# Another merged order of two lanes' steps in the second half of a two-layer perceiver

**Profiler page.** The page is one execution under the profiler, slowest core; times in us unless marked ns, Lnnn a source line. Parts: engine busy times, 40 slices in busy tenths (PEclk is TensorE's granted clock), DMA queues, the critical chain, the costliest instruction groups (busy, mean ns, idle before and its releaser), DMA issues.

```text
span 2936.3 us, 94094 instructions
## 1 busy us (share of the span) xinstructions
PE 2370.1 (81%) x35446; PEld 1816.4 (62%) x35479; DVE 1759.2 (60%) x4744; ACT 1198.2 (41%) x3016; POOL 491.7 (17%) x614
## 2 busy tenths in 40 slices
PE   2788888888888888888888878888888888758882
PEld 1566666666666666666666656666666666646661
DVE  4566666666666666666666656655556665445555
ACT  1446555555655555555555542222222222112220
POOL 2111111111111111111111111111111111112220
PEclk9899999999999999999999989999999999889996
DMA  5011111111111111111111140000000000112226
GB/s 194 28 48 52 48 52 43 54 38 48 52 48 52 48 52 34 48 52 48 52 48 52 36 173 17 16 13 16 16 16 16 14 16 13 67 55 67 68 68 193
DMA packets 86060, 152.29 MB, mean 52 GB/s; under 512 B 11224, under 2 KB 39904, under 8 KB 84576
## 3 DMA queue, kind: packets, MB, share of 16 engines
q1 hardware_dynamic: 73136, 117.81, 13.0%
q0 software_dynamic: 6528, 17.87, 1.6%
q10 hardware_dynamic: 6192, 13.38, 1.2%
HBM read 120.40 MB, written 28.62 MB: 51 GB/s over the span
## 4 chain that ended last, share of the span: by engine, by line
issue 50%; PE 25%; DVE 9%; POOL 7%; ACT 4%; DMA 2%; DVEq 2%; SPq 0%; POOLq 0%; ACTq 0%
PE ps L385 16%; POOL mem L469 3%; PE ps L1509 3%; PE ps L1194 2%; POOL x L1066 2%; POOL rstd L1060 2%; PE ps L1146 1%; DVEq L1487 1%; DVE mem L1378 1%; DVE mem L1557 1%; DMA y_tok<-mem 1%; DVE mem L1408 1%; DVE mem L1409 1%; DVE mem L1412 1%; DVE mem L1352 1%
## 5 line engine op out<-in xcount | busy, mean ns | idle before, releaser
L792 ACT ACTIVATE mem<-ps 128x512 f32<-128x512 f32 (+6 forms) x800 | 433.0, 559 | 545.7 <-PE ps L385 265.1
L385 PE MATMUL ps<-mem 128*128 128x256 f16 (+1 forms) x4224 | 554.6, 289 | 124.1 <-DVE mem L1378 79.7
L385 PEld LDWEIGHTS ps<-mem 128*128 128x128 f16 x4224 | 419.4, 103 | 232.3 <-DVE mem L1378 83.2
L385 PE MATMUL ps<-xt,mem 128*128 128x128 f16 x4608 | 281.7, 220 | 29.0 <-DVE xt L1333 29.0
L385 PEld LDWEIGHTS ps<-xt,mem 128*128 128x128 f16 x4608 | 262.5, 98 | 42.3 <-DVE xt L1333 38.8
L842 ACT ACTIVATE mem<-ps,neg_max 128x257 f32<-128x257 f32 x512 | 236.9, 476 | 37.0 <-DVE neg_max L1029 34.1
L469 POOL TENSOR_TENSOR mem<-mem 128x514 f16<-128x514 f32 x136 | 159.6, 1186 | 502.1 <-ACT mem L464 502.1
L1060 POOL TENSOR_TENSOR rstd<-var_eps,neg_half 128x1 f32<-128x1 f32 x128 | 70.1, 548 | 860.5 <-DVE var_eps L896 860.5
L1029 DVE TENSOR_REDUCE neg_max<-ps 128x2 f32<-128x514 f32 x256 | 176.4, 689 | 60.9 <-PE ps L686 60.9
L1509 PE MATMUL ps<-mem 128*128 x576 | 156.6, 396 | 33.7 <-ACT mem L1535 33.1
L686 PE MATMUL ps<-mem 64*128 64x257 f16 x1536 | 133.6, 290 | 49.8 <-ACT mem L842 45.2
(11 more groups left out here) (252 smaller groups left out, 4226.2 us busy)
## 6 DMA issues: line engine op xcount, KB each, us to landing
mem<-in_ctx_t SPq DMA_DIRECT2D x136, 257.0 KB, 3.4
mem<-in_ctx_n SPq DMA_DIRECT2D x136, 256.0 KB, 3.3
mem<-x_sorted SPq DMA_DIRECT2D x74, 128.5 KB, 2.1
mem<-y_pairs SPq DMA_DIRECT2D x32, 256.0 KB, 3.9
mem<-in_experts ACTq DMA_DIRECT2D x7, 768.0 KB, 8.6
x<-in_x_tok SPq DMA_DIRECT2D x34, 128.0 KB, 2.4
x_mid<-x SPq DMA_DIRECT2D x32, 128.0 KB, 1.7
x<-x_mid SPq DMA_DIRECT2D x32, 128.0 KB, 2.0
```

What stands on the lines that cost most here:

```text
L385: last = pe.matmul(dst, a, b, start=i == 0 and j == 0, stop=i == n - 1 and j == 2)
L792: act.activation(dst, src, ACT.Copy).then_inc(*did(done))
```

**Old kernel.**

| what | value |
| --- | --- |
| median of 3 runs | 2940.49 us (2937.81 to 2944.34) |
| the profiled execution's own time | 2938.52 us |
| its span in the profile | 2936.3 us |
| busy over the span: TensorE, VectorE, ScalarE, GpSimd | 2370.1 us (81%), 1759.2 us (60%), 1198.2 us (41%), 491.7 us (17%) |
| in one stretch of 25.60 us of the second half: TensorE, VectorE, ScalarE, GpSimd | 21.28, 15.35, 6.26, 3.81 us |
| granted TensorE clock in that stretch | 0.93 |

**Task.**

```python
x = x + L0_xattn(layernorm(x), ctx);  x = x + L0_attn(layernorm(x));  x = x + L0_ffn(layernorm(x))
x = x + L1_xattn(ctx, layernorm(x))
# second half
xn = layernorm(x)                                     # "5" in the step names
Q, K, V = xn @ W_Q + b_Q, xn @ W_K + b_K, xn @ W_V + b_V   # 16 heads of 64
attn = softmax(Q @ K.T / 8)                           # within a sequence
x = x + (attn @ V) @ W_O + b_O
xn = layernorm(x)                                     # "6" in the step names
scores = softmax(xn @ gate_w.T)                       # 8 experts
top_vals, idx = top_k(scores, 2)
z = (silu(xn @ sw1.T) * (xn @ sw2.T)) @ sw3.T         # shared expert
# third part: rows xn * top_vals, sorted by expert, through the experts; then summed with x + z
```

**Modification.** Three of the five strings of the second half are replaced; GpSimd's and SyncE's stay. No step is added, removed or altered.

```diff
     "second": dict(
-        tensor=("ooyyyoyoyyyyyoyoyo"),
-        scalar=("ooyooyooooyy"),
-        vector=("yyyyooyoyoooooyyoooyooyooooyyoooyyooyoooooooo"),
+        tensor=("oyyyoyyyyoyyooyooy"),
+        scalar=("yooooyooooyy"),
+        vector=("yyyyyyooyooyooooyyoyooyoooooyoyoooooyoooooooo"),
         gpsimd=("yoooo"),
         sync=("o"),
     ),
```

**Forecast.** A closed loop through the landing was taken to bound each slot: 6.63 + 1.32 + 2.69 + 4.05 + 12.67 = 27.36 us, plus 0.6, 28.0. That is 2.4 over 25.58, times 31, about 74 us slower: 3012 us, range 2982 to 3034.

**After the run.** Slower: a run takes 2.2% more time than it did.

The median went from 2942.41 us (four runs) to 3006.93 us (four runs, 3002.78 to 3011.22): ratio of the runs 1.0225, 95% interval 1.0206 to 1.0245 (the two medians alone give 1.0219). That is 64.5 us, or 2.1 us for each of the 31 merges.

The account below looks back on a forecast made before the run.

Parts of the forecast that it names:

- a closed loop: Second-half slot: pair_u, landing, younger xn, products, projection, back to pair_u; 28.0 us a slot against 25.58.
- the landing was hidden in the old order: Old order: younger xn, made after the older rows land, ends 2.27 us before the turn, hidden by the output projection.
- the two products: Loop term on TensorE: the younger tile's first two query/key products, put at 2.69 us.
- the projection: Loop term on TensorE: the older tile's output projection, put at 4.05 us.
- row numbers to xn: Loop term from pair_u's end through the landing of the older rows to the younger xn's end, 6.63 us.
- turn to first product: Loop term on TensorE: from the younger tile's turn to its first query/key product, 1.32 us.
- the rest of the slot: Loop term for the remaining way up to pair_u: 16.68 less 4.01 us, 12.67 us.
- VectorE's bookkeeping: Gate's small steps on VectorE move behind the score maximum, ahead of pair_u; estimated 0.6 us more a slot.
- The strongest way to the other side: Landing early enough, TensorE's 2.53 us wait filled and nothing replacing it: 78 us less, 2862 us; chance of faster 0.06.

**Why the prediction was right, and where its terms were off.**

- **Main cause: the landing of the sorted rows came onto the path.** The new order puts the younger tile's turn and first products ahead of the older tile's output projection. They need xn, and GpSimd makes xn's rstd only after the previous tile's rows have landed. The prediction expected each slot to become a closed loop, from one tile's row numbers through writes, landing, xn, products, projection and gate to the next row numbers, and so a slower kernel. That held: the slot grew from 25.58 to 28.04 us. The runs show that it is the landing. With the wait for it alone moved to SyncE the changed order fell from 3006.93 to 2954.09 us, 53 of the 64.5 us that it had lost, while the old order stayed (2943.93 us against 2939.82). The 10 us that remain between these two orders go with a wait for xn of 1.01 us a slot, as the issue of the writes still stands ahead of the rstd; that was not tested apart. With writes and wait both moved behind the rstd, the two orders took the same time, 2887.49 and 2888.39 us; the old order gains there too, by another cause: its writes no longer stretch the attention output. And with the rstd 1.27 us later the changed order took 3053.6 us, 1.51 us more in each slot, the old one 2942.01.
- **The claim that the landing was hidden in the old order held.** xn ended 2.27 us before TensorE asked for it; a later rstd and an earlier one (wait moved to SyncE) both left that order within 0.2% of its time.
- **The sum came out right partly by luck; two of its terms were wrong.** The prediction added up a slot of 28.0 us, and for it took the two products at 2.69 us and the projection at 4.05 us, as they stood in the old order. In the changed kernel's slot from 2225.84 us they took 4.83 and 2.62 us. In both orders TensorE waits, and the work behind the wait runs partly at 1.2 GHz: before, the projection, with a granted clock of 0.64 over 2243.45 to 2247.50; after, the products:

```profile
2234.00:2238.84 4.84, 4.83 (x49) 0.53 0.00 0
2238.84:2241.46 2.62, 2.62 (x28) 1.00 0.00 0
```

  (Columns: stretch, length; PE busy, instructions; granted clock; DMA share; GB/s.) The step that failed is the reading of a length of before as belonging to the instruction, where it belonged to its place, the first large group of products behind the attention output and the waits that follow it. It cost 2.14 us in one term and gave back 1.43 in the other, 0.71 us more in all. The other terms: row numbers to xn 6.32 us (6.63 forecast, with xn's end at 2232.33), turn to first product 1.62 (1.32), the rest of the slot 12.59 (12.67 and an estimated 0.6 for VectorE's bookkeeping, a growth that the trace does not show). With 0.06 us between xn and the turn they sum to 28.04 us; that the forecast was 28.0 is because the 0.71 us too little met 0.68 us too much in the rest of the slot. The Trainium skill, page "TensorE: Matmul & The Clock Gate", section "What's actually happening", says that the clock has only two states, half and full, with idling leading to half. This trace agrees: in the slot of before the clock stood at 1.00 for most of the wait and at 0.50 from 2243.00 us; cut into pieces of 0.5 us, the projection shows 0.50 up to 2246.00 and 1.00 from 2246.50 us, so its 0.64 is a stretch that changes over within. That the long wait alone does it is not shown: with writes and wait moved behind the rstd, the changed order's products were slow in six of ten slots though at most 0.36 us was waited for xn and 0.93 us for the turned rows.
- **74 us were forecast, 64.5 measured.** The slots of the two traces agree with the forecast: between 1851 and 2522 us before and 1861 and 2620 us after, their mean grew from 25.80 to 28.09 us, 2.30 us each and 71 us for 31, and the two profiled executions differ by 69.8 us. The medians differ by less, 64.5 us; the four runs before spread over 8.9 us and the four after over 8.4. (The forecast time of 3012 us is 74 us on the profiled execution's 2938.52 us.) Slots are not all alike: in the changed order the two products alone took from 4.24 to 5.30 us.
- **The strongest way to the other side** was that the 2.53 us of waiting would be filled and nothing take its place, 2862 us. The wait was filled, but xn's took its place: 2.97 us a slot. Only with the writes and the wait for them put behind the rstd did the changed order come near that, 2887.49 us.

From the start of the second write's issue to the start of the rstd, 2228.18 to 2230.91 us, it took 2.73 us, issue and landing together, for 128 rows of 1,028 bytes. The Trainium skill, page "DMA: Bandwidth & Descriptors", section "Anatomy of one DMA — SWDGE (gpsimd) path", puts about 2.0 us of such a transfer down to a fixed part, most of it the confirmation that the last byte has landed; by its fit an estimate is 2.3 us for 131.6 KB. The trace's 2.73 us is of that size and somewhat more.

**What to carry to other kernels.**

Before moving a step ahead of another, follow its inputs through the slower engines' queues: a wait that GpSimd takes for a buffer's sake stands in front of everything it does next, and it costs nothing only as long as the consumer comes later. Close the loop over a whole slot and sum it, rather than count the wait that is to be filled. A wait for a transfer that only frees a buffer belongs on a queue with nothing urgent behind it: on SyncE it was worth 53 us in the changed order and nothing in the old one.

**What the runs showed that was not expected.**

- With the row writes issued under the attention output, 128 small products of 32x32, that step took 2.38 us instead of 1.52 (start to start of its copy) at a granted clock of 1.00. The rows of the products cover 1.82 us instead of 1.49 with no transfer under way (DMA share 0.00), so it is not the transfers that stretch them; GpSimd's issuing lies there, but was not tested apart from them. The other 0.53 us lies between the last product and the copy, where the DMA share is 0.66; why the copy starts late stays open. The projection, with products of 128x256, was not stretched: with the writes under it, it took 2.63 us from its start to the next step at full clock, against 2.62 us in the changed kernel with no transfer under it.
- Moving the writes, and with them the wait, away from there gained 52 us in the old order, by the traces half by that stretch and half because the projection then met the full clock in six of ten slots. The waits ahead of it differ by only 0.5 us (2.53 and 2.01 us). Why some of these slots fall to half clock and others, with the same rows, do not stays open.
